# A transformer layer on eight cores: packed constants, block statistics issued ahead of the projections, two key heads side by side

## The diff under test

The eleven loads of constants on ScalarE's queue, which all count on one semaphore, become three (biases and angles in one tensor of 152 columns; identity and gate weights; the mask), each with its own semaphore, and each consumer waits for its own. In the first stage the casts, squares and statistics of the next block are issued earlier among the projections of the block before, in the orders of all engines; some casts that stood between rotations now stand ahead of them, and `scale` and `variance` move with them. The first two key heads of block 0 are projected together: a quarter of the features for one head, the same quarter for the other, then the next quarter. The work itself is the same.

```diff
-            for dst, src in [(emask[:], emask_h), (identf[:], ident_h),
-                             (gate_s[:], gate_h), (cos_s[:], cos_h),
-                             (ssin_s[:], ssin_h), (bqf[:], bq_h),
-                             (bkf[:], bk_h), (bvf[:], bv_h), (bof[:], bo_h),
-                             (b1f[:], b1_h), (b2f[:], b2_h)]:
-                a.dma_start(out=dst, in_=src).then_inc(consts_in, 16)
+            a.dma_start(out=small[:], in_=small_h).then_inc(small_in, 16)
+            a.dma_start(out=identf[:], in_=ident_h).then_inc(ident_in, 16)
+            a.dma_start(out=emask[:], in_=emask_h).then_inc(emask_in, 16)
...
-                    g.wait_ge(consts_in, 16 * 11)
-                    g.tensor_copy(ident[:], identf[:]).then_inc(consts_pool)
+                    g.wait_ge(ident_in, 16)
+                    g.tensor_copy(ident[:], identf[:, 0:128]).then_inc(consts_pool)
...
-                def project(o, b):
+                def project(*obs):
+                    for o, b in obs:
+                        n = n_pre[o, b]
+                        tile_in(t, o)
+                        if n >= 2:
+                            t.wait_ge(pre_out, n - 1)
+                    for q in range(4):
+                        for o, b in obs:
+                            n = n_pre[o, b]
+                            t.wait_ge(xn_done, 4 * b + q + 1)
+                            for c in range(4 * q, 4 * q + 4):
...
                 for k in range(4):
                     statistics(k)
-                project(0, 0)
-                project(1, 0)
+                project((0, 0), (1, 0))
                 statistics(4)
-                project(2, 0)
                 statistics(5)
-                project(3, 0)
+                project((2, 0))
                 statistics(6)
+                project((3, 0))
                 statistics(7)
+                project((Q0, 0))
                 norm(t, 0)
-                project(Q0, 0)
-                project(Q1, 0)
+                project((Q1, 0))
+                project((0, 1))
+                norm(t, 1)
+                project((1, 1))
                 statistics(8)
-                project(0, 1)
-                project(1, 1)
                 statistics(9)
-                norm(t, 1)
-                project(2, 1)
                 norm(t, 2)
+                project((2, 1))
...
@@ VectorE
                 for k in range(4):
                     cast_x(k)
-                v.wait_ge(consts_in, 16 * 11)
-                v.tensor_mul(bqcos[:], bqf[:], cos_s[:])
+                v.wait_ge(small_in, 16)
+                v.tensor_mul(bqcos[:], bqf, cos_s)
...
                 variance(0)
-                normalise(0)
-                normalise(1)
-                normalise(2)
-                normalise(3)
-                cast_x(4)
-                rotated(0, 0)
-                cast_x(5)
-                rotated(1, 0)
-                cast_x(6)
-                rotated(2, 0)
-                cast_x(7)
-                rotated(3, 0)
+                for k in range(4):
+                    normalise(k)
+                for k in range(4, 8):
+                    cast_x(k)
+                for kv in range(KVH):
+                    rotated(kv, 0)
...
+                v.wait_ge(emask_in, 16)
                 for g in range(STEPS + LAG):
```

More of the change, by code:

```diff
@@ L60, in build_nc @@
     p2_h = dram("p2_t", [NHB * C, HB * 128])
[L61 to L68, removed]
+    small_h = dram("small", [128, 152])
     emask_h = dram("emask", [128, 512])
-    ident_h = dram("ident", [128, 128])
-    gate_h = dram("gate_w", [128, NC_ * 8])
+    ident_h = dram("ident_gate", [128, 128 + NC_ * 8])
     r1T = dram("r1T", [C, TH], kind="Internal")
@@ L88, in build_nc @@
     ones_f = at("ones_f", 128, 128, F32, 1152)
[L89 to L94, removed]
+    small = at("small_s", 128, 152, F32, 512)
+    cos_s, ssin_s, b1f, bof, b2f, bqf, bkf, bvf = (
+        small[:, lo:hi] for lo, hi in
+        [(0, 16), (16, 32), (32, 96), (96, 112), (112, 128), (128, 144),
+         (144, 148), (148, 152)])
     bqcos = at("bqcos", 128, H, F32, 2368)
@@ L97, in build_nc @@
     shq = at("shq", 128, H, F32, 2496)
-    bkf = at("bkf", 128, KVH, F32, 2560)
     bkcos = at("bkcos", 128, KVH, F32, 2592)
@@ L111, in build_nc @@
     bkrot = at("bkrot", 128, KVH, F32, 3232)
-    bvf = at("bvf", 128, KVH, F32, 3264)
     up_b = [at(f"up_b{i}", 128, 4, F32, 3168 + 32 * i) for i in range(2)]
@@ L152, in build_nc @@
     bma_b = at("bma_b", 128, 512, BF16, S0 + 19 * KB)
-    identf = at("identf_s", 128, 128, F32, QB + 62 * KB)
-    gate_s = at("gate_s", 128, NC_ * 8, F32, QB + 63 * KB)
+    identf = at("identf_s", 128, 128 + NC_ * 8, F32, QB + 62 * KB)
     pr = [at(f"pr{i}", 128, 1024, BF16, S0 + 2 * KB * i) for i in range(RING)]
@@ L182, in build_nc @@
     with es, nc.Block() as block:
-        consts_in = sem("consts_in")
+        small_in = sem("small_in")
+        ident_in = sem("ident_in")
+        emask_in = sem("emask_in")
         consts_pool = sem("consts_pool")
@@ L319, in build_nc @@
         K0, Q0, Q1 = 0, KVH, KVH + 1
[L320 to L326, removed]
+        pre = [(0, 0), (1, 0), (2, 0), (3, 0), (Q0, 0), (Q1, 0),
+               (0, 1), (1, 1), (2, 1), (3, 1), (Q0, 1), (Q1, 1),
+               (0, 2), (1, 2), (2, 2), (3, 2), (Q0, 2), (Q0, 3),
+               (0, 3), (1, 3), (2, 3), (3, 3)]
         NPRE = len(pre)
@@ L464, in statistics @@
                     last.then_inc(x_sums)
-                def project(o, b):
[L467 to L479, removed]
+                def project(*obs):
[9 more added lines that the diff above has]
+                            for c in range(4 * q, 4 * q + 4):
+                                x0 = c * T + b * 512
+                                last = t.matmul(
+                                    psk[n % 2][:],
+                                    tile(o)[:, c * 128:(c + 1) * 128],
+                                    xn1[:, x0:x0 + 512],
+                                    start=(c == 0), stop=(c == NC_ - 1))
+                            if q == 3:
+                                last.then_inc(pre_mm)
                 def values(j):
@@ L497, in _ @@
                     statistics(k)
-                project(0, 0)
-                project(1, 0)
+                project((0, 0), (1, 0))
                 statistics(4)
-                project(2, 0)
                 statistics(5)
-                project(3, 0)
+                project((2, 0))
                 statistics(6)
+                project((3, 0))
                 statistics(7)
+                project((Q0, 0))
                 norm(t, 0)
-                project(Q0, 0)
-                project(Q1, 0)
+                project((Q1, 0))
+                project((0, 1))
+                norm(t, 1)
+                project((1, 1))
                 statistics(8)
-                project(0, 1)
-                project(1, 1)
                 statistics(9)
-                norm(t, 1)
-                project(2, 1)
                 norm(t, 2)
+                project((2, 1))
                 statistics(10)
-                project(3, 1)
-                project(Q0, 1)
+                project((3, 1))
                 statistics(11)
+                project((Q0, 1))
                 norm(t, 3)
-                project(Q1, 1)
+                project((Q1, 1))
                 values(0)
@@ L525, in _ @@
                 norm(t, 5)
-                for j in range(2, 8):
-                    values(j)
[L528 to L544, removed]
+                values(2)
+                values(3)
+                project((0, 2))
+                project((1, 2))
+                statistics(12)
+                statistics(13)
+                project((2, 2))
+                statistics(14)
+                project((3, 2))
+                statistics(15)
+                project((Q0, 2))
+                norm(t, 6)
+                values(4)
+                norm(t, 7)
+                for j in range(5, 12):
+                    values(j)
+                project((Q0, 3))
+                project((0, 3))
+                project((1, 3))
                 norm(t, 8)
-                project(2, 3)
+                project((2, 3))
                 norm(t, 9)
-                project(3, 3)
+                project((3, 3))
                 for j in range(12, 16):
@@ L599, in _ @@
                 a.wait_ge(consts_dve, 3)
-                for kv in range(KVH):
-                    rotate(kv, 0)
-                    squares(4 + kv)
+                squares(4)
+                squares(5)
+                rotate(0, 0)
+                rotate(1, 0)
+                squares(6)
+                rotate(2, 0)
+                squares(7)
+                rotate(3, 0)
                 scale(1)
@@ L606, in _ @@
                 rotate(Q1, 0)
+                squares(9)
                 rotate(0, 1)
-                squares(9)
                 rotate(1, 1)
```

(90 more changed lines are left out.)

## The program it belongs to

```python
def _layernorm(x, axis=-1, eps=1e-5):
    m = jnp.mean(x, axis=axis, keepdims=True)
    v = jnp.var(x, axis=axis, keepdims=True)
    return (x - m) / jnp.sqrt(v + eps)

def attn(x, wq, bq, wk, bk, wv, bv, wo, bo):      # H=16, KV=4, D=128, T=2048
    q = (x @ wq.T + bq).reshape(B, T, H, D)
    k = (x @ wk.T + bk).reshape(B, T, KV, D)
    v = (x @ wv.T + bv).reshape(B, T, KV, D)
    q = q * cos_q + _rotate_half(q) * sin_q       # angle by head number
    k = k * cos_k + _rotate_half(k) * sin_k
    scores = einsum('btkgd,bskd->bkgts', qg, k) * D ** -0.5
    scores = scores + tril(ones((T, T)))          # adds 1, masks nothing out
    p = softmax(scores)
    return einsum('bkgts,bskd->btkgd', p, v).reshape(B, T, C) @ wo.T + bo

x = x + attn(_layernorm(x), ...)
h = gelu(_layernorm(x) @ proj1.T + proj1_bias)    # 2048 -> 8192, exact
x = x + h @ proj2.T + proj2_bias                  # 8192 -> 2048
```

## The kernel as it stood

| | |
|---|---|
| time, median of 3 runs | 2989.6 us (2988.0 to 2990.34) |
| the profiled execution: time, span of its slowest core | 3012.85 us, 3011.3 us (core 5) |
| spans of the 8 cores in it | 2978.5 to 3011.3 us |
| mean granted TensorE clock by core | 0.978 (cores 2 to 5), 0.988 or 0.989 (the others) |
| busy share | PE 96%, DVE 28%, ACT 28%, POOL 6% |
| PE busy, tenths, 40 slices of 75 us | 2799999999999999999999999999999999999999 |
| PE granted clock, tenths, same slices | 7887999999999999999999999999999999999999 |
| DMA engines busy, tenths, same slices | 8300100100104359755555555559755555555566 |

### Profiler output for the unedited kernel

The page is one execution under the profiler, slowest core; times in us unless marked ns, Lnnn a source line. Parts: engine busy times, 40 slices in busy tenths (PEclk is TensorE's granted clock), DMA queues, the critical chain, the costliest instruction groups (busy, mean ns, idle before and its releaser), DMA issues.

```text
span 3011.3 us, 41307 instructions; the slowest of 8 cores (2978.5 to 3011.3 us)
## 1 busy us (share of the span) xinstructions
PE 2901.6 (96%) x16352; PEld 1431.4 (48%) x16352; DVE 835.1 (28%) x1358; ACT 832.2 (28%) x772; POOL 167.6 (6%) x320
## 2 busy tenths in 40 slices
PE   2799999999999999999999999999999999999999
PEld 0244666665666444444444444444444444444444
DVE  2332655556555368411001001001001001001001
ACT  1433777777778411210010110110110110100100
POOL 1000000000000000000000000000000000000000
PEclk7887999999999999999999999999999999999999
DMA  8300100100104359755555555559755555555566
GB/s 201 110 3 8 16 15 8 15 12 12 16 8 106 78 77 199 151 77 77 76 76 75 76 77 77 77 91 224 139 76 76 76 76 77 77 77 77 77 104 134
DMA packets 62825, 233.83 MB, mean 78 GB/s; under 512 B 7984, under 2 KB 8240, under 8 KB 60592
## 3 DMA queue, kind: packets, MB, share of 16 engines
q0 software_dynamic: 44928, 163.60, 36.6%
q1 hardware_dynamic: 13824, 58.73, 6.5%
q10 hardware_dynamic: 3888, 8.86, 0.8%
HBM read 369.57 MB, written 25.17 MB: 131 GB/s over the span
## 4 chain that ended last, share of the span: by engine, by line
PE 93%; DVE 3%; DMA 2%; issue 1%; ACT 1%; ACTq 0%; DVEq 0%
PE psD L1241 29%; PE psSS L1262 15%; PE psS L1262 15%; PE psD L1111 7%; PE pv L853 7%; PE sc L814 7%; PE psQ L831 6%; PE psk L475 2%; PE psvt L489 2%; DMA b2f<-b_fm 2%; ACT pr L919 1%; PE psN L374 1%; DVE pr L933 1%; PE psT L870 1%; PE psS L459 0%
## 5 line engine op out<-in xcount | busy, mean ns | idle before, releaser
L1241 PE MATMUL psD<-xb,w_bf 128*128 128x512 bf16 x4096 | 885.5, 379 | 0.0
L1241 PEld LDWEIGHTS psD<-xb,w_bf 128*128 128x128 bf16 x4096 | 400.8, 98 | 483.6 <-issue 0.6
L1280 ACT ACTIVATE hblk<-psD,b1f 128x1024 bf16<-128x1024 f32 x128 | 142.6, 1114 | 1504.0 <-PE psD L1241 1504.0
L1262 PE MATMUL psSS<-hblk,w_bf 128*128 128x512 bf16 x2048 | 452.5, 379 | 0.0
L1262 PE MATMUL psS<-hblk,w_bf 128*128 128x512 bf16 x2048 | 452.5, 379 | 0.0
L853 PEld LDWEIGHTS pv<-v,pr 128*128 128x128 bf16 x4096 | 272.4, 98 | 124.3 <-issue 25.8
L853 PE MATMUL pv<-v,pr 128*128 128x129 bf16 x4096 | 321.5, 220 | 10.0 <-DVE on L967 9.5
L1262 PEld LDWEIGHTS psSS<-hblk,w_bf 128*128 128x128 bf16 x2048 | 200.5, 98 | 241.5
L1262 PEld LDWEIGHTS psS<-hblk,w_bf 128*128 128x128 bf16 x2048 | 200.3, 98 | 241.7
L919 ACT ACTIVATE pr<-sc,up_b 128x1024 bf16<-128x1024 f32 x256 | 282.4, 1114 | 111.6 <-PE sc L814 111.3
L814 PE MATMUL sc<-qbuf,kbuf 128*128 128x512 bf16 x1024 | 306.0, 381 | 3.5 <-ACT pr L919 2.1
(11 more groups left out here) (99 smaller groups left out, 1221.4 us busy)
## 6 DMA issues: line engine op xcount, KB each, us to landing
w_bf<-p_t POOLq DMA_DIRECT2D x256, 512.0 KB, 6.0
xst<-x_t SPq DMA_DIRECT2D x16, 1024.0 KB, 6.3
w_bf<-wo_t POOLq DMA_DIRECT2D x32, 512.0 KB, 6.1
outT<-r1b SPq DMA_DIRECT2D x32, 512.0 KB, 7.8
w_bf<-wq_t POOLq DMA_DIRECT2D x16, 512.0 KB, 6.1
r1acc<-xT SPq DMA_DIRECT2D x16, 512.0 KB, 18.3
r1b<-xT SPq DMA_DIRECT2D x16, 512.0 KB, 8.0
r1T<-r1b ACTq DMA_DIRECT2D x16, 512.0 KB, 8.3
```

Of the source, the lines that this page charges most:

```text
L1241: last = t.matmul(psh[n % 2][:, ns * 512:(ns + 1) * 512], tile(w)[:, c * 128:(c + 1) * 128], xn2_cols(hf, c, ns), start=(c == 0), stop=(c ...
L1262: last = t.matmul(pso2[n % 2][:, ns * 512:(ns + 1) * 512], tile(w)[:, hc * 128:(hc + 1) * 128], hblk[:, o:o + 512], start=(hc == 0), stop= ...
L1280: a.activation(hblk[:, hc * TH:(hc + 1) * TH], psh[n % 2][:], AF.Gelu, bias=b1f[:, k:k + 1]).then_inc(h_gelu)
```

## Forecast, written ahead of the run

TensorE was taken to set the kernel's end, so only its lost time in the first 150 us could come back. 28 + 14 - 4 = 38 us gained gave 2952 us, range 2934 to 2970.

## Timing with the edit

Change in run time: -1.3%.

| | before | after |
|---|---|---|
| time | 2989.6 us (2988.0 to 2990.34) | 2950.1 and 2951.2 us |
| ratio after / before, 95% interval | | 0.987 (0.9847 to 0.9894) |
| spans of the 8 cores in the profiled execution | 2978.5 to 3011.3 us | 2944.5 to 2948.5 us (core 6 slowest) |

The kernel became faster by 39 us. In two further executions of the changed kernel one die ran at a lower granted clock and took over 300 us more, as some executions of the kernel before do too; such executions are left out on both sides.

What follows compares the result with a forecast made beforehand.

Steps and rivals of the forecast that it cites:

- The place of the loss: Start of block 0: sums complete at 24.4 us, VectorE waits until 56.5 for constants, TensorE projects first at 64.1.
- The term for the start: First projection, block 0: packed loads issued first move its start from 64.1 to 36 us, 28 us gained.
- the 31 us that the prediction had worked out: Block 0: time near which normalised rows would come once the constants no longer delay VectorE.
- The term for the order: First stage, 90 to 150 us: new order fills about three quarters of 18.4 us TensorE idle, 14 us gained.
- The charge for the clock: Attention moved into the stretch before about 300 us, clock 0.81 at 180 to 210: up to 8 us lost, 4 taken.
- The way to slower that the prediction named: Denser start prolongs reduced clock, 38 us lost, late x tiles 10 more: 3000 us; slower 0.03.

## Afterwards

### Why the prediction was right, and which of its terms were not

The forecast was 2952 us, from 28 us for an earlier start, 14 for a better filled TensorE, less 4 for a reduced clock. Measured were 2950.1 and 2951.2. The mechanism and the sum were right; the sizes of the terms were not, and that their errors cancelled was luck.

**The main cause is the late arrival of the constants.** With the constants packed and nothing else changed the kernel took 2956.4 to 2956.7 us against 2990.4: 34 of the 39 us. The place of the loss was read rightly: in the kernel before the sums of block 0 were complete at 24.4 us, VectorE stood until 56.5 for the last of eleven small loads, and TensorE projected first at 64.1. The time won there is not lost again behind: from the first key projection to the last values the first stage takes 188.7 to 192.1 us before (the four cores with an undisturbed clock) and 188.7 to 190.7 with the constants packed alone. The cores of the kernel before show it among themselves, for they run the same program and got their constants at different times (only cores with an undisturbed clock):

| core | VectorE takes up the biases | span |
|---|---|---|
| 7 | 48.8 us | 2978.5 us |
| 0 | 51.4 us | 2981.0 us |
| 6 | 57.1 us | 2987.5 us |
| 1 | 58.0 us | 2986.6 us |

Against core 7, 8.3 us later at the start (core 6) is 9.0 us later at the end, and 9.2 us (core 1) is 8.1. As the slowest core counts, the latest of the eight arrivals sets the time, but for the few us by which equal cores differ anyway (2950.4 to 2955.2 us with the constants packed alone).

**The term for the start was too small: 28 us forecast, 34 measured.** The prediction took 64.1 us as the old start of the projections and 36 as the new, since it put the second key tile, which the pair needs, midway between the first and the last landing of four (27.6 and 45.4 us). In the full change TensorE began at 32.9 us (core 6), so the second tile came 3 us before the midpoint. With the constants packed alone, where one tile is enough, TensorE began at 30.7 us (core 7), after VectorE's first rows, near the 31 us that the prediction had worked out for them. Taking the midpoint for the second of four tiles, and letting the pair wait for it, was the error.

**Why the constants were late: too many packets, each of which waited its turn.** Here is what the queues moved on core 5 of the kernel before: packets, megabytes and share of the 16 engines' time. q10 is ScalarE's queue with the constants, q1 the queue of x, q0 that of the weights. The stretches are 4 to 16, 16 to 20 and 20 to 60 us:

```profile
q1 hardware_dynamic: 458, 3.36, 89.4%
q10 hardware_dynamic: 455, 0.34, 10.1%
...
q10 hardware_dynamic: 856, 0.06, 14.6%
...
q0 software_dynamic: 1303, 4.76, 72.2%
q1 hardware_dynamic: 556, 4.03, 29.7%
q10 hardware_dynamic: 245, 0.02, 0.6%
```

From 4 to 16 us the constants got one packet for each packet of x, 455 against 458, though theirs held a tenth of the bytes. So it was the number of their packets that counted, 1584 for 0.47 MB. From 16 to 20 us, when x and the weights together moved only 128 packets, 856 of them went through. The last 245, 0.02 MB, then took until 56 us beside the weights, which GpSimd issues from 13.6 us on, and x. The changed kernel has 432 packets for the same bytes. From 4 to 16 and 16 to 18 us on its core 6 ScalarE's queue moved

```profile
q10 hardware_dynamic: 404, 0.45, 15.8%
...
q10 hardware_dynamic: 6, 0.00, 0.6%
```

and was empty before the first weights moved, near 19 us. How much of the wait was due to x and how much to the weights was not tried.

So there are two cures, and either is enough. Packing: with three loads and a single wait for all of them the kernel took 2957.0 to 2959.3 us. Place: with all eleven loads, the four needed ones issued first and waited for alone, 2957.7 to 2958.7. Splitting the wait without moving the loads was not enough: 2974.9 and 2978.0 us, with VectorE held until 39.5 to 41.4.

The section "Queues, rings and completion order" of the Trainium skill's page DMA: Bandwidth & Descriptors says that each DMA engine takes turns between the queues with work and moves a whole packet of one before it goes to the next. The 455 packets against 458 agree with it. That the last 245 were so much slower than the others fits it too, if they lay on a few of the 16 engines. The trace doesn't name the engine of a packet, but it holds the time of each of the 16 steps by which a load raises its semaphore. On core 5 of the kernel before the last 24 of 176 steps came in six groups of about four, at 25, 32, 38, 45, 47 to 50 and 52 to 56 us. With the eleven loads kept and the needed ones issued first, on core 4, the last six came one by one at 27.2, 34.2, 41.5, 49.0, 56.1 and 62.8 us, as if one engine had been left with six loads. From 22 to 60 us the queues of that core moved

```profile
q0 software_dynamic: 986, 3.59, 59.0%
q1 hardware_dynamic: 734, 5.36, 42.3%
...
q10 hardware_dynamic: 48, 0.02, 0.2%
```

A sixteenth of x's 734 packets is 46, next to the 48 small ones: one engine's share of turns. This is inferred from counts, and why some engines were behind at 20 us stays open.

**The term for the order was too large: 14 us forecast, 6 to 10 measured.** The new order alone, with the eleven loads, took 2980.1 to 2981.7 us, 10 less than before; on top of the packed constants it is worth 6 (2956.6 to 2950.6, within the width of the intervals of the two ratios). The traces show the gain in the stage itself: from the first key projection to the last values it takes 189.9 us in the mean of the eight cores with the constants packed alone and 180.7 in the full change, 9.2 less, of which 1.3 go back, since the pair starts that much later in the mean. The idle time at 90 to 150 us did go, as forecast: 18.4 us before, 3.4 after. With packed constants and the old order TensorE waits, from 30 to 225 us on core 7 (what it waits for, us, times, longest):

```profile
PE psS L447 <- DVE xn L625: 18.4, 5, 9.1
PE psk L463 <- DVE xn L648: 9.2, 4, 6.6
```

The first row is the statistics that wait for a cast. In the changed kernel it is gone, but others stand in its place (same stretch, core 6):

```profile
PE psN L359 <- DVE norms L369: 9.6, 2, 6.5
PE psk L464 <- DMA wkbf<-wk_t: 8.2, 1, 8.2
PE psk L464 <- DVE xn L661: 3.0, 2, 2.0
PE psk L464 <- DVE qbuf L668: 3.0, 1, 3.0
```

The largest is a turn of the new lists. TensorE comes to a norm product that must wait until VectorE has read the one before it (`norms`), and VectorE has that read behind the normalisation of the next block. The timeline of core 6:

```profile
156.94 1.23 DVE L661 TENSOR_TENSOR xn<-xn,bma_b 128x2048 bf16<-128x2048 bf16 x1
158.08 0.68 DVE L369 TENSOR_REDUCE norms<-psN 128x1 f32<-128x512 f32 x1
...
158.91 0.59 PE L359 MATMUL psN<-nsq,ones 128*128 128x512 bf16 x1 [6.55 <-DVE norms L369]
```

So 6.6 us of the filled time go back in one place. A list without that wait was not tried. The two key heads side by side are not what helps: with the pair alone undone the kernel took 2952.4 to 2953.6 us, and the first stage ended at the same time (213.8 against 213.6 us in the mean of the eight cores).

**The charge for the clock should not have stood.** The prediction took 4 us off the gain, because TensorE, fully busy at 180 to 210 us, was granted only 0.81 of its clock, and work that moved forward might have met that stretch. This was read from core 5 of the profiled execution before, which took 3012.9 us in place of 2989.6. That was one of four disturbed cores. Core 0 and core 5 in the same execution, 150 to 300 us (stretch, length, busy time of PE, PEld, DVE, ACT, POOL, then PEclk, DMA share, GB/s):

```profile
150.00:300.00 150.00, 142.80 (x835) 72.11 (x850) 65.41 (x110) 75.33 (x81) 1.06 (x2) 0.99 0.05 8
...
150.00:300.00 150.00, 145.99 (x603) 62.68 (x602) 49.35 (x72) 53.25 (x62) 0.53 (x1) 0.79 0.03 7
```

Cores 0, 1, 6 and 7 had 0.98 or more there, and their slowest span, 2987.5 us, fits the timed 2989.6, since the time lies 1.6 us above the span in both profiles. Why cores 2 to 5 were held lower in that execution is not known. After the change all eight cores have a mean of 0.994 or 0.995. The way to slower that the prediction named, a reduced clock drawn out by the denser start, did not show (its terms, 42 us gained and 48 lost, give 2996 us, not the 3000 stated): from 120 to 150 us the changed kernel is granted 1.00 with TensorE busy 29.8 of 30 us.

The sum held because the errors cancelled: 28 + 14 - 4 was forecast; 34 + 6 came, each against its own comparison, and 39 in all. The sum lay within 2 us of the measured time, but what it had right is the place of the loss and the direction of the two gains.

### What to carry to other kernels

Small constants that gate the first stage belong at the head of their queue and in few packets, ahead of any large transfer: here the number of their packets, and not their bytes, said when they would land. A wait split by consumer gave 12 to 16 of the 34 us here, because the loads that it names were still in the queue behind others: look at the packets that are left when the big transfers begin. Before a clock or a start is read from a profile, compare all cores: here four of them were disturbed, and the differing arrivals on the others gave the price of the wait for free.

### What the runs showed of the hardware that was not expected

- Beside the busy queue of x the queue of small packets got one packet for one, whatever their size: 455 against 458 from 4 to 16 us, with 0.34 MB against 3.36. A small rest then took long: from 20 us on 245 packets, 0.02 MB, took 36 us, after 856 packets in the 4 us before. In the kernel with the needed loads first, the last of the six others landed 55.1 us after its issue.
- The arrival of the same loads differs between the cores of one execution: in the kernel with the new order and the old loads VectorE could go on at 38.4 us on core 1 and at 56.6 to 59.1 on the seven others. At 22 us 8 of the 176 steps of the count were missing on core 1, and 24 on core 7.
- The landing times that the profile gives to loads that share a semaphore are not their own: 14.3 us for one load under a shared count of eleven, 36.0 under a count of four. The section "Why a DMA increments its semaphore by 16 and not by 1" of the Trainium skill's page DMA: Bandwidth & Descriptors says that only the full count means that the data has landed, because the engines finish one by one and increments of a later load can fill in for an earlier one. The two figures agree with it: the count of eleven stood at seven loads' worth by 19 us, though in the kernel with the split wait the fourth to seventh load were in only at 41.
